# Two-layer GraphSAGE kernel: 29 matmul quads in place of 24, and 91 row-fetched steps in place of 25

**Trace summary.** One profiled execution on the slowest core, in us unless ns is written; L12 is line 12 of the kernel. 1 busy time (PEld: TensorE's weight loads), 2 busy tenths in 40 slices (PEclk: granted clock), 3 DMA queues, 4 the chain that ended last, 5 costly groups with the idle time before them and its releaser, 6 DMA issues.

```text
span 4051.7 us, 42771 instructions
## 1 busy us (share of the span) xinstructions
PE 1995.0 (49%) x8613; PEld 998.4 (25%) x8627; DVE 2491.7 (61%) x5985; ACT 1408.9 (35%) x3990; POOL 3040.6 (75%) x3217
## 2 busy tenths in 40 slices
PE   4355542101011110010467777777778777877726
PEld 4254431000000000000232232323223332333214
DVE  6577764333333333333468778787787878788835
ACT  5344443333233333332453333333333333333321
POOL 7777777777777777777767777777777777777776
PEclk7565555555555555555778999998999999989967
DMA  6333333333333333333333334333434343434347
GB/s 198 98 106 127 116 127 116 106 106 110 111 105 106 105 106 105 106 105 109 99 87 121 113 120 127 124 121 118 126 117 128 113 131 113 132 116 129 109 141 200
DMA packets 238689, 481.67 MB, mean 119 GB/s; under 512 B 61400, under 2 KB 155864, under 8 KB 213592
## 3 DMA queue, kind: packets, MB, share of 16 engines
q0 software_dynamic: 102432, 210.04, 20.0%
q1 hardware_dynamic: 129304, 267.12, 18.2%
q10 hardware_dynamic: 6688, 1.78, 0.2%
HBM read 247.29 MB, written 231.41 MB: 118 GB/s over the span
## 4 chain that ended last, share of the span: by engine, by line
POOL 36%; DMA 25%; issue 15%; ACTq 6%; ACT 5%; DVE 5%; DVEq 4%; SPq 1%; PE 1%; POOLq 0%
POOL G L589 33%; DMA G<-feat_tab,SRC 12%; DMA G<-h_tab,SRC 12%; DVEq L970 4%; ACTq L686 3%; DVE S L976 3%; POOL U L589 3%; ACTq L701 3%; ACT pM L723 2%; ACT pT L723 2%; DMA U<-scan,eidx 1%; SPq L485 1%; ACT U L660 0%; DVE odd L1071 0%; PE pM L1225 0%
## 5 line engine op out<-in xcount | busy, mean ns | idle before, releaser
L589 POOL DMA_INDIRECT G<-feat_tab,SRC x1463 | 1390.0, 950 | 448.1 <-issue 383.3
L589 POOL DMA_INDIRECT G<-h_tab,SRC x1454 | 1375.2, 946 | 455.5 <-issue 347.3
L723 ACT ACTIVATE pM<-G,EW 128x128 f32<-128x128 f32 x1444 | 531.8, 371 | 1283.9 <-DMA G<-feat_tab,SRC 510.6
L723 ACT ACTIVATE pT<-G,EW 128x128 f32<-128x128 f32 x1473 | 540.7, 370 | 1091.6 <-DMA G<-feat_tab,SRC 630.3
L1260 PE MATMUL pH<-CP 128*128 128x98 bf16 x1563 | 300.3, 360 | 1255.4 <-DVE CP L992 1255.4
L973 DVE SCALAR_TENSOR_TENSOR S<-S,C,pT 128x128 f32<-128x128 f32 x782 | 272.1, 348 | 630.3 <-ACT pT L723 570.0
L1287 PE MATMUL pM<-U,A 128*128 128x512 f16 x1172 | 471.5, 402 | 192.0 <-DVE U L1054 99.6
L1287 PE MATMUL pM<-CP,A 128*128 128x512 f16 x1180 | 476.2, 404 | 173.5 <-DVE CP L1054 101.4
L1260 PEld LDWEIGHTS pH<-CP 128*128 128x128 bf16 x1563 | 218.3, 146 | 1334.6 <-DVE CP L992 1290.1
L973 DVE SCALAR_TENSOR_TENSOR S<-S,C,pM 128x128 f32<-128x128 f32 x780 | 271.6, 348 | 355.4 <-ACT pM L723 304.1
L1287 PE MATMUL pC<-CP,A 128*128 128x512 f16 x1180 | 470.2, 398 | 0.0
(11 more groups left out here) (208 smaller groups left out, 1995.0 us busy)
## 6 DMA issues: line engine op xcount, KB each, us to landing
scan<-S SPq DMA_DIRECT2D x97, 1032.0 KB, 4.2
scan<-S SPq DMA_DIRECT2D x97, 1024.0 KB, 4.4
GA<-h_tab ACTq DMA_DIRECT2D x1664, 0.5 KB
GA<-feat_tab ACTq DMA_DIRECT2D x1536, 0.5 KB
G<-feat_tab,SRC POOLq DMA_INDIRECT x1463
G<-h_tab,SRC POOLq DMA_INDIRECT x1454
feat_tab<-F SPq DMA_DIRECT2D x24, 256.0 KB, 2.5
h_tab<-A SPq DMA_DIRECT2D x24, 256.0 KB, 2.4
```

Of the source, the lines that this page charges most:

```text
L589: pool.indirect_dma_start(out=dst, out_offset=None, in_=table, in_offset=bass.IndirectOffsetOnAxis(ap=idx, axis=0)).then_inc(s, 16)
L723: act.activation(scaled(t), v, ACT.Copy, scale=EW[:, t:t + 1]).then_inc(s_mul, 1)
```

**Old kernel.**

| | before |
|---|---|
| median of three runs | 4044.64 us |
| profiled execution: its own time | 4053.49 us |
| profiled execution: span of the trace | 4051.7 us |
| GpSimd (POOL) busy | 3040.6 us, 75% |
| VectorE (DVE) busy | 2491.7 us, 61% |
| TensorE (PE) busy | 1995.0 us, 49% |
| ScalarE (ACT) busy | 1408.9 us, 35% |
| chain that ended last: POOL / DMA / issue | 36% / 25% / 15% |
| GpSimd busy from 250 to 1900 us (phase 0) | 1247.6 of 1650 us, 1320 instructions |
| GpSimd busy from 2800 to 3400 us (phase 1) | 453.8 of 600 us, 480 instructions |
| VectorE busy from 2800 to 3400 us | 474.9 of 600 us |
| TensorE busy from 2800 to 3400 us | 468.7 of 600 us, granted clock 0.91 |

**Task.**

```python
h = maximum(layernorm(x), 0)                       # 12500 x 128
feat = relu(h @ W_pool + b_pool)
w = edge_weight / maximum(segment_sum(edge_weight, dst), EPS)[dst]
neigh = segment_max(feat[src] * w[:, None], dst)   # phase 0 of the kernel
rst = h @ W1_self + neigh @ W1_neigh + b1
h1 = relu(rst / maximum(norm(rst, axis=1), EPS))
neigh2 = segment_sum(h1[src] * w[:, None], dst) / maximum(deg, 1)   # phase 1
out = x + relu(h1 @ W2_self + neigh2 @ W2_neigh + b2)
```

**Modification.** Phase 1 gets 29 quads, one for every 50 steps, in place of 24, one for every 60. ScalarE issues 2.25 single-row DMAs a multiply in place of 1.125, and so fetches 25 steps of phase 0 and 26 of phase 1. SyncE, which issued only whole-tile transfers, fetches 25 further steps of phase 0 and 27 of phase 1 row by row, 28 or 36 rows in each block of 16 steps, ahead of the block's store. By these counts GpSimd's gathers fall from 1463 to 1425 in phase 0 and from 1454 to 1394 in phase 1.

```diff
-Q2 = [(1, SPL + 60 * i, 60) for i in range(24)]
+Q2 = [(1, SPL + 50 * i, 50) for i in range(29)]
...
-RATE = 1.125
+RATE = 2.25
...
-ROWA = [(phase, row_step(phase, m)) for phase in range(2) for m in range((12, 13)[phase])]
+ROWA = [(phase, row_step(phase, m)) for phase in range(2) for m in range((25, 26)[phase])]
...
+NGP = 2
+RLP = 32
+PACE = [[28 if phase == 0 and 7 <= b < 37 else 36 for b in range(NB)] for phase in range(2)]
+DUE = [[sum(pace[:b]) for b in range(NB + 1)] for pace in PACE]
+def sync_step(phase, m):
+    b = min(b for b in range(NB + 1) if DUE[phase][b] >= P * (m + 1)) + 1
+    return [t for t in range(T * b + 8, T * b + 12) if (phase, t) not in AAT and (phase or t not in XAT)][0]
+NRP = [len([b for b in range(NB - 2) if DUE[phase][b] // P < DUE[phase][b + 1] // P]) for phase in range(2)]
+ROWS_SP = [(phase, sync_step(phase, m)) for phase in range(2) for m in range(NRP[phase])]
...
-FETCHED = set(ROWA)
+FETCHED = set(ROWA) | set(ROWS_SP)
...
+        GP = sb("GP", [P, NGP, D])
...
@@ store_blocks (SyncE)
                 all_done(sp, (s_fst, s_hst)[phase], NGR)
+                if phase == 0:
+                    sp.wait_ge(s_ix, 1)
...
+                    fetch_rows(phase, b)
                     m = len(r) if b < NB - 1 else LAST
                     sp.wait_ge(s_cmb, phase * TS + r[0] + m)
...
+            def fetch_rows(phase, b):
+                for q in range(DUE[phase][b], min(DUE[phase][b + 1], P * NRP[phase])):
+                    k, p = phase * NRP[0] + q // P, q % P
+                    if p == 0 and k >= NGP:
+                        ph, before = ROWS_SP[k - NGP]
+                        sp.wait_ge(s_mul, ph * TS + before + 1)
+                    if p % RLP == 0:
+                        ahead[:] = [sp.alloc_register(f"prow{k}_{p + r}") for r in range(RLP)]
+                        sp.load(ahead, IX[len(ROWA) + k:len(ROWA) + k + 1, p:p + RLP])
+                    at = sp.snap(ahead[p % RLP], donate=True)
+                    sp.dma_start(GP[p:p + 1, k % NGP, :].bitcast(U8),
+                                 flat[phase][bass.ds(at, 4 * D)].rearrange("(a d) -> a d", a=1))\
+                        .then_inc(s_prow[k % NGP], 16)
...
@@ multiply (ScalarE)
+                elif (phase, t) in PAIR:
+                    k = PAIR[phase, t]
+                    act.wait_ge(s_prow[k % NGP], 16 * P * (k // NGP + 1))
+                    v = GP[:, k % NGP, :]
```

More of the change, by code:

```diff
@@ L95, in row_step @@
     return [t for t in range(T * b + 11, T * b + 7, -1) if phase or t not in XAT][0]
-ROWA = [(phase, row_step(phase, m)) for phase in range(2) for m in range((12, 13)[phase])]
+ROWA = [(phase, row_step(phase, m)) for phase in range(2) for m in range((25, 26)[phase])]
 NRA = [len([1 for ph, t in ROWA if ph == phase]) for phase in range(2)]
 AAT = {pt: m for m, pt in enumerate(ROWA)}
+NGP = 2
[7 more added lines that the diff above has]
+ROWS_SP = [(phase, sync_step(phase, m)) for phase in range(2) for m in range(NRP[phase])]
+PAIR = {pt: m for m, pt in enumerate(ROWS_SP)}
 ORDER = [{t: n for n, t in enumerate(steps)} for steps in STEPS]
-assert all(t < TS and pt not in PAT for pt in ROWA for t in pt[1:])
-FETCHED = set(ROWA)
+assert all(t < TS and pt not in PAT for pt in ROWA + ROWS_SP for t in pt[1:])
+FETCHED = set(ROWA) | set(ROWS_SP)
 GORD = [(0, t) for t in SEQ if (0, t) not in PAT and (0, t) not in FETCHED] + \
@@ L347, in build @@
         s_arow = [sem(f"s_arow{i}") for i in range(NGS)]
+        s_prow = [sem(f"s_prow{i}") for i in range(NGP)]
         s_ixl = sem("s_ixl")
@@ L528, in store_blocks @@
                 sp.dma_start(tab[:, r[LAST]:TS, :], SR[phase][:, (NB - 1) % NS, LAST:len(r), 0:w]).then_inc(s_tail, 16)
+            ahead = []
+            def fetch_rows(phase, b):
[11 more added lines that the diff above has]
+                        .then_inc(s_prow[k % NGP], 16)
             def load_nodes(g):
@@ L1441 @@
     srcq = np.stack([srcs[:, list(quad_steps(u))].T.reshape(-1) for u in range(QN)])
-    srcr = filled(np.stack([srcs[:, t] for _, t in ROWA]), 0, P, 0)
+    srcr = filled(np.stack([srcs[:, t] for _, t in ROWA + ROWS_SP]), 0, P, 0)
     given = [filled(x, 0, NP, 0), srcs[:, order], srcq, srcr, dstx, filled(edge_weight, 0, EP, 0),
```

**Estimate beforehand.** GpSimd was taken to bound both phases, with the bound passing to VectorE in phase 1. 4044.6 - 47 (phase 0) - 15 (phase 1) = 3982 us, between 3935 and 4045.

**Outcome.** The kernel now needs 1.1% less time.

The changed kernel takes 4001.27 us, the median of four runs (3998.07 to 4001.62); the kernel before took 4045.4 us in the same comparison. The ratio is 0.989 with a 95% interval of 0.9872 to 0.9907, so 44 us are gone, where 62 were forecast. The time lies in the stated range. The profiled execution took 4001.62 us, its span is 3999.7 us.

A forecast was written before the change was run, and what follows sets the result against it.

The forecast's parts named there:

- Phase 0: 38 x 1.25 = 47 us, all kept.: Phase 0: gathers fall from 1463 to 1425, 47 us go, all kept since VectorE has no picks and ScalarE has slack.
- The bound passes to VectorE, at 1.14 us a step.: Phase 1: with 29 quads VectorE needs about 57 us for 50 steps, GpSimd 55.4, so VectorE becomes the bound.
- the best case: Phase 1: of 75 us of gathers, 1450 x 0.017 = 25 us at best remain once VectorE bounds.
- ScalarE needs 0.92 us a step, below 1.14, which takes part of the 25 us: Phase 1: ScalarE at 2.25 rows needs 0.37 + 1.25 x 0.33 + 1.0/7 = 0.92 us; little left for waits.
- 15 us kept: Phase 1: gain counted in the forecast, out of 25 us at best.
- The term for the address loads: ScalarE's step: a load of 16 addresses takes about 1.0 us, counted as 1.0/7 us a step.
- The term for a usual issue: ScalarE's step: a second row issue adds 0.33 us, counted as 1.25 x 0.33 us a step.
- The strongest way to slower: ScalarE becomes the bound because two queues issue rows.: ScalarE: issues cost say 0.6 us, 1.26 us a step, near 4300 us; milder 4070 us; slower by over 0.2%: chance 0.13.
- SyncE: 12 us of issues in a block of 18 us.: SyncE: 36 rows at ScalarE's 0.33 us take 12 us in a block of about 18 us, which fits.
- 1.0 us for a load of 16 addresses.: ScalarE: price of one address load, about 1.0 us, taken from the profile rows before the change.

**Why the prediction was right in direction and range, and 19 us too fast.**

**Main cause of the outcome.** The change takes 98 gathers off GpSimd, the slowest engine of the kernel, at 1.25 us each: 38 in phase 0, 60 in phase 1. Phase 0 gave all of its part (46.5 us between two traces) and phase 1 none (1811.8 us before, 1813.5 us after), which together are the 44 us measured. Of the 75 us freed in phase 1, about 25 were out of reach: VectorE with 29 quads needs 1.127 us a step, 1761.6 us in all, as the kernel with ScalarE's address loads left out shows. The other 50 went into waits on the multiplies of ScalarE, whose own work (about 1.1 us a step) had come close to VectorE's just when the 29 quads took VectorE's slack away. With the new quads alone the kernel gained 25.6 us, with the new rows alone 95.3 us, with both 43 us; with both, but ScalarE's rows in phase 1 back at 1.125 a multiply, it took 3959.1 us, 42 us less than the change.

**Phase 0: 38 x 1.25 = 47 us, all kept.** Right: 46.5 us. VectorE has no picks there, and the gathers keep their pace.

**"The bound passes to VectorE, at 1.14 us a step."** The order of the engines was read rightly, the size was a little off, and that made the ceiling too low. With ScalarE relieved (its address loads left out, 3950.5 us) phase 1 with 29 quads ran at 1761.6 us, 1.127 us a step: a step with a pick takes 1.10 us, not 1.11. So VectorE would have let 50 us of the 75 through, not the 25 that the sum took as the best case. An error of 0.013 us in a step is 20 us over 1563 steps, as much as the gain that it was to size.

**"ScalarE needs 0.92 us a step, below 1.14, which takes part of the 25 us"; 15 us kept.** This is the step that failed. It named the right engine and the right mechanism, and mis-sized it: the loss is not 10 us but 52. The term for the address loads was too small. It took 1.0 us for one; the changed kernel's trace shows 1.31 us as the median, 1.55 us on average in phase 1, 2.44 us on average near a block's store and up to 4.2 us, and the issue behind a load takes 0.47 us in place of 0.23. The term for a usual issue was right (0.32 us for each further one), but the sum had no term for the slow ones (121 of 2871 over 0.6 us, 0.07 us a step), nor for ScalarE's four copies at each quad (0.05 us a step). The sum is then about 1.1 us a step in place of 0.92, against 1.127 for VectorE. And it compared two means: ScalarE can be only one group of four steps ahead, and VectorE, with a pick in nearly every step, can't make good what it loses while a load takes 3 us. Leaving out the loads gave 50.8 us back; taking the rows of phase 1 from 2.25 to 2.0 a multiply gave 51.3 us back with each load ahead of the first multiply of a group, and 51.8 us ahead of the last. So a small relief of ScalarE is enough, and the runs do not single out the loads against the issues as what has to go.

**That the sum came so close is partly luck.** In phase 1 it put VectorE's ceiling 25 us too low (25 us of gain for 50) and ScalarE's loss 42 us too small (10 us for 52). The two errors have opposite signs, and 17 us are left of them.

**The strongest way to slower: ScalarE becomes the bound because two queues issue rows.** Half of it came true. ScalarE did hold phase 1 back, but not because two queues issue rows: its issue takes 235 ns as the median both with SyncE's 6656 rows beside it and without them, issues over 0.6 us are about as many (121 of 2871 with, 104 of 2887 without), and without SyncE's rows the kernel is 38 us slower, not faster. On this the Trainium skill, page "DMA: Bandwidth & Descriptors", section "Rules for kernel authors", says that spreading DMAs over the issuing engines does not help bandwidth and only saves their issue time. The runs agree on the issue time, which is what SyncE's rows spare ScalarE and GpSimd; on bandwidth no run here tells.

**SyncE: 12 us of issues in a block of 18 us.** It fits, though more narrowly: 36 rows took 15.8 and 15.1 us in two blocks, since its loads of 32 addresses take 2.2 us each. That SyncE was off the path shows in the rows alone, where every gather kept its 1.249 us.

**1.0 us for a load of 16 addresses.** This was read from a row of 1.56 us for two issues, less 0.56 us for two others. No load stands in that row: one of its issues took 0.43 us and the other 1.04 us. The view of the address tile in the same trace had the price, 1.22 us as the median and 4.9 us at the longest. The Trainium skill, page "DMA: Bandwidth & Descriptors", section "Latency and other measured facts", gives about 600 ns as the floor of such a register load (`tensor_load`). No load here, of 16 or 32 addresses, took less than 1.18 us.

**What to carry to other kernels.**

When several engines take over work from the slowest one, price each part alone and together: two changes that each gave nearly their full gain alone (25.6 and 95.3 us) gave 43 us together, because one used up the slack that hid the stalls of the other. Compare engines coupled by a lead of one group not by their means alone, but with the longest stall in the view of the tile or line (median 1.3, longest 4.2 us) set against the lead. When the bound has moved, look for the smallest step back: with 2.0 rows a multiply in place of 2.25 and 28 quads in place of 29, GpSimd set the pace again and the kernel took 3935.6 us in place of 4001.3.

**What the runs showed of the hardware.**

- A load of 16 addresses from SBUF into registers holds ScalarE's queue for 1.31 us (median), one of 32 holds SyncE's for 2.20 us; the difference is 0.06 us an address, if the two engines are alike in this. From 0.5 us before to 3 us after the issue of a 1 MB store the loads took 2.44 us (64 loads of 16) and 3.69 us (26 loads of 32) on average. That was read from the trace; no run tested it, and its cause is open.
- Single-row DMAs from ScalarE cost 0.32 us of its queue each, the first of a step being mostly hidden by the multiply; doubling their number and adding as many from SyncE left the median of an issue at 0.235 us. Some issues take over 0.6 us, from 2300 to 3800 us 32 of 1454 before and 51 of 2851 with the new rows alone, but 78 of 1472 with the new quads alone and 121 of 2871 with both, so the number of rows does not decide it; with both but only 16 different rows read by ScalarE it was 65 of 2856. Why is open.
- The gathers' pace of 1.25 us (1.248 to 1.251) held in every kernel in which nothing else bound, from 1454 gathers down to 1401 in phase 1, beside up to 4.5 such rows a step.
